# Two of sixteen C products of a state-space layer, made on GpSimd from a copied row instead of on VectorE

## The chip, the cores and the metric

The kernel runs on the 8 cores of one Trainium2 chip. Each core works alone on its own inputs (a batch element and a half of its tokens) and writes its own 128 rows of the result. The metric is device microseconds of the slowest core, as a median over executions. A core has TensorE (PE: matrix products, results into PSUM), VectorE (DVE), ScalarE (ACT), GpSimd (POOL) and the DMA queues, which SyncE (SP) and ScalarE issue. Each engine runs its own instructions in their written order; between engines they wait on semaphores. GpSimd's instructions in this kernel read and write SBUF only; VectorE and ScalarE also read PSUM.

## The reference

A block with two layers. Each layer adds a gated selective state-space part (over a context of 256 tokens, 256 channels, 16 states) and a gated feed-forward part: in layer 0 a mixture of 64 experts with the top 8 chosen, in layer 1 a network with ternary weights. The change is in layer 0's state-space part:

```python
def step(state, xs):
    d_t, B_t, C_t, u_t = xs
    dA = jnp.exp(d_t[..., None] * A)
    state = state * dA + (d_t * u_t)[..., None] * B_t[:, None, :]
    y_t = jnp.einsum('ben,bn->be', state, C_t)
    return (state, y_t)
_, ys = jax.lax.scan(step, state0, xs)
y = jnp.moveaxis(ys, 0, -1)
y = y + D[None, :, None] * u
y = y * jax.nn.silu(z)
...
x = x + jnp.tanh(g_xattn[0]) * _L0_xattn_ref(ctx_1024, _layernorm(x, axis=-1), ...)
x = x + jnp.tanh(g_ffn[0]) * _L0_ffn_ref(_layernorm(x, axis=-1), ...)
```

The step over time is linear for each of the 16 states n by itself, so y is the sum over n of (state n over time) times (row n of C over time).

## The kernel before, in words

The kernel holds channels on the 128 partitions and the two channel halves (h) times 256 tokens along the free side, so one instruction of a state has 128x512 elements. Layer 0's state-space part is a loop over the 16 states k. For each state:

- ScalarE makes the decays exp(delta A) of state k straight into a PSUM bank (`exp_dA`, L479, two instructions); the bank is one of two, so state k+2 waits until the scan of state k has ended.
- TensorE spreads row k of B and of C over all partitions by matrix products with a one-hot matrix, two rows at a time, into PSUM (`spread_B0`, L700; `spread_C0`, L708). ScalarE copies the pair of B rows to SBUF (`copy_B0`, L459).
- GpSimd multiplies delta u with row k of B (`bmul0`, L348). Four buffers `dBu` hold the results. States 0 and 1 are made by VectorE.
- VectorE runs the scan over time (L1049), state into one of three buffers `hs`, and multiplies it with row k of C, read from PSUM (`cmul0`, L1061), into one of three buffers `prod`. Its order is scan k, then product k-1.
- TensorE adds the products of all states in a PSUM bank (`ysum`, L715); it does so in the order of the states.

Between these steps the engines carry other work of the same program. GpSimd makes two pieces of the split expert weights (`rest_of`, L365) after its products of states 9 and 12, and after state 15 it makes silu(z) (L390) and its product with C's last row (`cz`, L393). ScalarE copies `cz` into PSUM (L550); VectorE multiplies state 15 with that (L1067). What follows is one chain: TensorE turns y (L765), VectorE adds it to x and normalises, with ScalarE's square root (L559, behind two table loads) between, TensorE turns the result and runs 34 products that keep it busy (L665) and the router's logits (L789). Then comes the mixture of experts (about 51 to 164 us), in which layer 1's scans are woven in, and last the ternary network.

The order is written out by hand: each engine has its own list of instructions. On GpSimd it is `for k in range(2, DS): bmul0(k)`, with `rest_of` behind the states named in `EARLY_REST`. On ScalarE it is a loop over k that makes the decays of state k+2 first, then the copy of a pair of B rows where k is odd, then other work of that k (at k = 7 `take_proj1`, L441 and L443).

Of the kernel before, what the change touches and what calls it, by code (L numbers as in the profile page):

```python
# [5 lines left out]
P = 128  # L6
# [16 lines left out]
NH = DI // P  # L23
DS = 16
# [35 lines left out]
SUMED = {4: 0, 9: 1, 15: 2}  # L60
STATE = {5 + k + k // 4: k for k in range(DS)}
LOAD_BC = {13: 4, 15: 5, 18: 6, 20: 7}
YACC = {s + NSP: k // 2 - 1 for s, k in STATE.items() if k % 2 and k > 1 and s + NSP < STEPS}


# [25 lines left out]
def flamingo_gated_block(nc, a, out):  # L91
# [6 lines left out]
    with ctx:  # L98
# [124 lines left out]
        def pickrow(n):  # L223

            return onehot[:, n:n + 1].broadcast_to([3 * BC, P])

        S = {}

        def sm(name):
# [27 lines left out]
        def _(sp):  # L257
# [19 lines left out]
            def load_bc(m):  # L277

                if m < NBC:
                    sp.wait_ge(sm(("bmul_done", "bmul_done", "cmul0", "ysum0")[m]), (DS - 2, DS - 2, DS - 1, DS - 1)[m])  # L280
                    sp.wait_ge(sm(("cz_moved", "cz_moved", "y0T_ready", "y0T_ready")[m]), (1, 1, NH, NH)[m])
                else:
                    sp.wait_ge(sm("bmul1_done"), 2 * (m - NBC + 1))
                    sp.wait_ge(sm("cmul1"), m - NBC + 1)
                b = scr_b[2 * m:2 * m + 2].rearrange("n t -> (n t)").unsqueeze(0).broadcast_to([P, 2 * L])
                c = scr_c[2 * m:2 * m + 2].rearrange("n t -> (n t)").unsqueeze(0).broadcast_to([P, 2 * OWN])
                sp.dma_start(Brows[m % NBC], b).then_inc(sm(f"ld_bc{m % NBC}"), 16)
                sp.dma_start(Crows[m % NBC], c).then_inc(sm(f"ld_bc{m % NBC}"), 16)
# [35 lines left out]
        def _(pool):  # L324
# [17 lines left out]
            def bmul0(k):  # L342
# [3 lines left out]
                if k >= NB:  # L346
                    pool.wait_ge(sm("scan_done"), k - NB + 1)
                pool.tensor_tensor(dBu[:, k % NB], du[0], Bs[:, m % 2, k % 2:k % 2 + 1, :].broadcast_to([P, NH, L]),  # L348
                                   ALU.mult).then_inc(sm("bmul_done"), 1)

            def yacc(m):

                pool.wait_ge(sm("cmul1"), m + 1)
                if m:
                    pool.wait_ge(sm("yacc1"), m)
                pool.tensor_tensor(y1[:], y1[:], prod1[m % 2], ALU.add).then_inc(sm("yacc1"), 1)  # L356
# [27 lines left out]

            for k in range(2, DS):
                bmul0(k)
                if k in EARLY_REST:
                    rest_of(*EARLY_REST[k])
            pool.wait_ge(sm("zt_ready"), 1)
# [27 lines left out]
        def _(act_e):  # L417
# [97 lines left out]
            for k in range(DS):  # L515
                if k + 2 < DS:
                    exp_dA(0, k + 2)
                if k % 2 == 1 and k // 2 + 2 < NPAIR:
                    copy_B0(k // 2 + 2)
                if k in (2, 4):  # L520
                    conv_tanh(k // 2 - 1)
                if k == 3:
                    act_e.wait_ge(sm("nmr_ready"), 1)
                    for j in range(NT):
                        ins = A(xn[:, j], xs[:, j], ACT.Identity, scale=rstd[:, j:j + 1], bias=nmr[:, j:j + 1])
                    ins.then_inc(sm("z_ready"), 1)
                if k == 5:
                    act_e.wait_ge(sm("z_ready"), 1)
                    link(A(zt[:], xn[:], ACT.Tanh, scale=0.5))
                    A(zt[:], zt[:], ACT.Identity, bias=1.0).then_inc(sm("zt_ready"), 1)  # L530
                if k == 7:
                    take_proj1()
                if k in EARLY_HI:
                    round_up(*EARLY_HI[k])
                if k == 13:
                    act_e.wait_ge(sm("halfD_ready"), 1)
                    for h in range(NH):
                        ins = A(y1[:, 0, h], us[1][:, h, L - OWN:], ACT.Copy, scale=halfD[:, h:h + 1])
                    ins.then_inc(sm("y1_ready"), 1)
                if k == 13:  # L540
                    act_e.wait_ge(sm("cc0_ready"), NPAIR)
                    A(c15[:, 0], PS[:, 3, L:2 * L], ACT.Copy).then_inc(sm("c15_ready"), 1)
                if k == 14:
                    A(eye2[0:E], ident[0:E, 0:E], ACT.Copy)
                    A(eye2[E:], ident[E:, E:], ACT.Copy).then_inc(sm("eye_ready"), 1)
            clear_first(DA1)
            round_up(EARLY - 1, (0,))
            act_e.wait_ge(sm("cz_ready"), 1)
            act_e.wait_ge(sm("cmul0"), DS - 2)
            A(bank(CZ), cz[:].rearrange("p h t -> p (h t)"), ACT.Copy).then_inc(sm("cz_moved"), 1)  # L550
            round_up(EARLY - 1, (1,))
            act_e.wait_ge(sm("y1_ready"), 1)
# [105 lines left out]
        def _(pe):  # L658
# [44 lines left out]
            def spread_C0(m):  # L703

                if m >= 2:
                    pe.wait_ge(sm("cmul0"), 2 * (m - 1))
                for i in range(2):
                    ins = pe.matmul(PS[:, 2 + m % 2, i * L:(i + 1) * L], pickrow(DS + 2 * m + i), CS[:], start=True, stop=True)  # L708
                ins.then_inc(sm("cc0_ready"), 1)

            def ysum(k):

                pe.wait_ge(sm("cmul0"), k + 1)
                for h in range(NH):
                    ins = pe.matmul(PS[:, Y0, h * L:(h + 1) * L], ident, prod[:, k % 3, h], start=False, stop=(k == DS - 2), skip_group_check=True)  # L715
                ins.then_inc(sm("ysum0"), 1)
# [50 lines left out]
                return ins  # L767

            for h in range(NH):
                pe.wait_ge(sm("cmul0"), DS + h)  # L770
                turn_y(prod[:, (DS - 1) % 3, h], h, True)
            for h in range(NH):
                pe.wait_ge(sm("yg_ready"), h + 1)
# [195 lines left out]
        def _(v):  # L969
# [64 lines left out]
            def scan(ly, k):  # L1034
# [7 lines left out]
                    v.wait_ge(sm("bmul_first"), k + 1)  # L1042

                if ly == 0 and k >= 3:
                    v.wait_ge(sm("cmul0"), k - 2)
                if ly == 1 and k >= 2:
                    v.wait_ge(sm("cmul1"), k // 2)
                decay = PS[:, DA0[k % 2] if ly == 0 else DA1, :]
# [41 lines left out]
            for k in range(DS):  # L1090
                scan(0, k)
                if k == 1:
                    v.wait_ge(sm("rstd_ready"), 1)
                    v.scalar_tensor_tensor(out=nmr[:], in0=mv[:, :, 0], scalar=-1.0, in1=rstd[:], op0=ALU.mult, op1=ALU.mult).then_inc(sm("nmr_ready"), 1)
                if 1 <= k < DS - 1:
                    cmul0(k - 1)
                if k == 5:
                    make_u1()
# [289 lines left out]
```

## Time and profile before

| | |
|---|---|
| median of 3 runs | 187.31 us |
| the runs | 186.93, 187.31, 210.19 us |
| the profiled execution: its time | 187.71 us |
| its span, slowest core | 185.7 us |
| spans of the 8 cores | 184.5 to 185.7 us |
| busy: PE, DVE, ACT, POOL | 175.4, 144.3, 125.5, 100.4 us |
| share of the span | 94%, 78%, 68%, 54% |
| granted TensorE clock, mean | 1.000 of full speed |

The profile is one execution, on its slowest core. Its span runs from the first to the last instruction; its time has 2.0 us more around it. Busy shares are means over stages with different limits. Layer 0's loop over the states lies between 15.5 and 43.4 us.

### The profile page before, as it was taken

To read this page: it belongs to the slowest core of one execution; us is meant where nothing else is said; L and a number is where in the kernel's file an instruction comes from. 1 tells how busy PE (TensorE), PEld (TensorE's weight loads), DVE (VectorE), ACT (ScalarE), POOL (GpSimd) and SP (SyncE) were. 2 spreads that over 40 slices of the span, in tenths; PEclk is the share of its full clock that TensorE was granted. 3 is DMA by queue.
4 is the path that set the end of the run, shared out by engine and by line. 5 is a ranking of instruction groups with operands and counts; after the bars stand their busy time and mean duration, and the time that the engine had idled before them with its cause. 6 is when DMAs were issued, how large, how long until landed. Compare 5 with 4: busy or idle time off the path is not lost.

```text
span 185.7 us, 3304 instructions; the slowest of 8 cores (184.5 to 185.7 us)
## 1 busy us (share of the span) xinstructions
PE 175.4 (94%) x1149; PEld 154.8 (83%) x1149; DVE 144.3 (78%) x256; ACT 125.5 (68%) x248; POOL 100.4 (54%) x94
## 2 busy tenths in 40 slices
PE   4999898969999999999999999999999999999994
PEld 4976666638899999999999999999999999876682
DVE  0589999998574569999489894898948989466993
ACT  2779799889964966888748886935868622432432
POOL 2039789899329975555845858558588020411100
PEclk9999999999999999999999999999999999999999
DMA  6899994041895775149789999998221100000000
GB/s 126 219 314 327 335 328 174 2 113 19 116 319 179 188 247 184 56 51 309 135 200 310 276 244 198 70 304 339 68 56 56 56 4 0 2 0 0 4 0 28
DMA packets 10896, 27.66 MB, mean 149 GB/s; under 512 B 1496, under 2 KB 2680, under 8 KB 10496
## 3 DMA queue, kind: packets, MB, share of 16 engines
q1 hardware_dynamic: 10592, 26.35, 52.4%
q10 hardware_dynamic: 288, 1.10, 2.0%
q8 instruction: 9, 0.15, 0.3%
q14 instruction: 7, 0.06, 0.1%
HBM read 27.29 MB, written 0.16 MB: 148 GB/s over the span
## 4 chain that ended last, share of the span: by engine, by line
PE 79%; DVE 7%; ACT 4%; issue 3%; POOL 2%; DMA 2%; DVEq 0%
PE banks L826 24%; PE banks L837 22%; PE banks L824 12%; PE banks L665 4%; DVE hs L1049 3%; DMA pa<-in_pa 2%; PE banks L715 2%; PE banks L661 2%; PE banks L809 2%; DVE prod L1061 1%; POOL dBu L348 1%; ACT banks L479 1%; PE banks L669 1%; PE banks L765 1%; PE banks L905 1%
## 5 line engine op out<-in xcount | busy, mean ns | idle before, releaser
L365 POOL TENSOR_TENSOR wlo<-rawgu,whi 128x512 fp32r<-128x512 f32 x48 | 61.3, 1300 | 30.1 <-ACT whi L468 30.1
L826 PE MATMUL banks<-xsp,whi 128*128 128x256 f32 x368 | 67.0, 282 | 0.0
L826 PEld LDWEIGHTS banks<-xsp,whi 128*128 128x128 f32 x368 | 57.2, 191 | 0.5
L824 PE MATMUL banks<-xsp,wlo 128*128 128x256 f32 x184 | 55.8, 303 | 0.0
L837 PE MATMUL banks<-rawd,work 128*128 128x256 f32 x192 | 44.9, 379 | 0.0
L1049 DVE TENSOR_TENSOR_SCAN hs<-banks,dBu 128x512 f32<-128x512 f32 x32 | 38.8, 1216 | 1.5
L837 PEld LDWEIGHTS banks<-rawd,work 128*128 128x128 f32 x192 | 34.9, 190 | 3.9
L581 ACT ACTIVATE work<-banks 128x512 f32<-128x512 f32 x24 | 14.3, 596 | 32.6 <-PE banks L826 31.0
L824 PEld LDWEIGHTS banks<-xsp,wlo 128*128 128x128 f32 x184 | 35.1, 191 | 0.5
L1151 DVE SCALAR_TENSOR_TENSOR work<-work,banks 128x512 f32<-128x512 f32 x24 | 16.4, 685 | 17.0 <-ACT work L581 16.9
L479 ACT ACTIVATE banks<-delta,Aneg 128x255 f32<-128x255 f32 x64 | 27.7, 466 | 2.8 <-DVE hs L1049 2.8
L468 ACT ACTIVATE whi<-rawgu 128x512 fp32r<-128x512 f32 x48 | 27.7, 621 | 0.0
L348 POOL TENSOR_TENSOR dBu<-du,B0s 128x512 f32<-128x512 f32 x14 | 17.5, 1272 | 3.4 <-ACT B0s L459 3.3
L356 POOL TENSOR_TENSOR y<-y,prod 128x512 f32<-128x512 f32 x8 | 10.2, 1281 | 13.1 <-DVE prod L1178 13.1
L1152 DVE TENSOR_TENSOR work<-work,banks 128x512 f32<-128x512 f32 x24 | 16.5, 687 | 0.8
L715 PE MATMUL banks<-prod,pb 128*128 128x256 f32 x60 | 15.6, 384 | 1.3 <-DVE prod L1061 1.3
L1159 DVE TENSOR_TENSOR work<-work,banks 128x512 f32<-128x512 f32 x24 | 16.3, 685 | 0.6
L715 PEld LDWEIGHTS banks<-prod,pb 128*128 128x128 f32 x60 | 10.3, 189 | 3.5 <-DVE prod L1061 2.5
L665 PE MATMUL banks<-CS,onehot 96*128 96x256 bf16 x99 | 12.3, 272 | 0.0
L446 ACT ACT_TABLE_LOAD x8 | 10.3, 1283 | 1.3 <-PEq L1382 1.2
L665 PEld LDWEIGHTS banks<-CS,onehot 96*128 96x128 bf16 x99 | 9.6, 98 | 1.6
L1061 DVE TENSOR_TENSOR prod<-hs,banks 128x512 f32<-128x512 f32 x15 | 9.8, 656 | 0.0
(195 smaller groups left out, 205.8 us busy)
## 6 DMA issues: line engine op xcount, KB each, us to landing
rawgu<-in_experts SPq DMA_DIRECT2D x24, 512.0 KB, 9.4
rawd<-in_experts SPq DMA_DIRECT2D x24, 256.0 KB, 8.2
stage<-in_wffn SPq DMA_DIRECT2D x2, 1024.0 KB, 15.7
B0s<-rows_b SPq DMA_DIRECT2D x4, 256.0 KB, 5.9
stage<-in_wffn ACTq DMA_DIRECT2D x1, 1024.0 KB, 14.4
taps<-in_taps SPq DMA_DIRECT2D x1, 640.0 KB, 7.4
cz<-rows_c SPq DMA_DIRECT2D x4, 128.0 KB, 7.6
hs<-rows_b SPq DMA_DIRECT2D x2, 256.0 KB, 6.9
```

What stands on the lines that cost most here:

```text
L348: pool.tensor_tensor(dBu[:, k % NB], du[0], Bs[:, m % 2, k % 2:k % 2 + 1, :].broadcast_to([P, NH, L]), ALU.mult).then_inc(sm("bmul_done"), 1)
L365: pool.tensor_tensor(wlo[:, s % NSP, z], rawgu[:, s % NGU, z], whi[:, s % NSP, z].bitcast(F32), ALU.subtract).then_inc(sm("lo_done"), 1)
L468: A(whi[:, s % NSP, z], rawgu[:, s % NGU, z], ACT.Copy).then_inc(sm("hi_done"), 1)
L479: ins = A(to, delta[ly][:, h, 1:], ACT.Exp, scale=Aneg[:, ly, h, k:k + 1])
L665: pe.matmul(bank(spare)[:, 0:L], pickrow(0), warm, start=True, stop=True)
L715: ins = pe.matmul(PS[:, Y0, h * L:(h + 1) * L], ident, prod[:, k % 3, h], start=False, stop=(k == DS - 2), skip_group_check=True)
L824: pe.matmul(to, l4[:, k, g, f], xsp[:, k, 0], start=(k == 0), stop=False)
L826: ins = pe.matmul(to, h4[:, k, g, f], xsp[:, k, i], start=False, stop=(i == 1 and k == KD - 1))
L837: ins = pe.matmul(PS[:, DOWN, j * D:(j + 1) * D], act[:, s % NACT, t], w3[:, b], start=(s == 0 and b == 0 and j == 0), stop=(s == STEPS - ...
L1049: v.tensor_tensor_scan(hs[:, k % 3 if ly == 0 else k % 2].rearrange("p h t -> p (h t)"), decay, dBu[:, n % NB].rearrange("p h t -> p (h t) ...
L1151: link(v.scalar_tensor_tensor(out=act[:, s % NACT], in0=act[:, s % NACT], scalar=1.0, in1=bank(GATE + s % 2), op0=ALU.add, op1=ALU.mult))
L1152: v.tensor_tensor(act[:, s % NACT], act[:, s % NACT], bank(UP + s % 2), ALU.mult).then_inc(sm("umul_done"), 1)
```

## The change

The products with C of states 3 and 7 (`ON_POOL`) leave VectorE's list. For each, ScalarE copies the row of C from PSUM into a new SBUF tile `crow` (one buffer), and GpSimd multiplies the state with it (`cmul0_pool`). VectorE, TensorE and ScalarE now wait on two counters (`cmul0` and `cmul0_pool`) where they waited on one; the sums of `ysum` keep their order.

```diff
--- before.py
+++ after.py
@@ -60,6 +60,7 @@
 SUMED = {4: 0, 9: 1, 15: 2}
 STATE = {5 + k + k // 4: k for k in range(DS)}
 LOAD_BC = {13: 4, 15: 5, 18: 6, 20: 7}
+ON_POOL = (3, 7)
 YACC = {s + NSP: k // 2 - 1 for s, k in STATE.items() if k % 2 and k > 1 and s + NSP < STEPS}
 
 
@@ -224,6 +225,15 @@
 
             return onehot[:, n:n + 1].broadcast_to([3 * BC, P])
 
+        crow = sb("crow", [P, 1, L])
+
+        def wait_cmul0(eng, n):
+
+            done = [k for k in ON_POOL if k < n]
+            eng.wait_ge(sm("cmul0"), n - len(done))
+            if done:
+                eng.wait_ge(sm("cmul0_pool"), len(done))
+
         S = {}
 
         def sm(name):
@@ -277,7 +287,7 @@
             def load_bc(m):
 
                 if m < NBC:
-                    sp.wait_ge(sm(("bmul_done", "bmul_done", "cmul0", "ysum0")[m]), (DS - 2, DS - 2, DS - 1, DS - 1)[m])
+                    sp.wait_ge(sm(("bmul_done", "bmul_done", "ysum0", "ysum0")[m]), (DS - 2, DS - 2, DS - 1, DS - 1)[m])
                     sp.wait_ge(sm(("cz_moved", "cz_moved", "y0T_ready", "y0T_ready")[m]), (1, 1, NH, NH)[m])
                 else:
                     sp.wait_ge(sm("bmul1_done"), 2 * (m - NBC + 1))
@@ -348,6 +358,14 @@
                 pool.tensor_tensor(dBu[:, k % NB], du[0], Bs[:, m % 2, k % 2:k % 2 + 1, :].broadcast_to([P, NH, L]),
                                    ALU.mult).then_inc(sm("bmul_done"), 1)
 
+            def cmul0_pool(k):
+
+                pool.wait_ge(sm("scan_done"), k + 1)
+                pool.wait_ge(sm("crow_ready"), ON_POOL.index(k) + 1)
+                if k >= 3:
+                    pool.wait_ge(sm("ysum0"), k - 2)
+                pool.tensor_tensor(prod[:, k % 3], hs[:, k % 3], crow[:].broadcast_to([P, NH, L]), ALU.mult).then_inc(sm("cmul0_pool"), 1)
+
             def yacc(m):
 
                 pool.wait_ge(sm("cmul1"), m + 1)
@@ -384,6 +402,8 @@
 
             for k in range(2, DS):
                 bmul0(k)
+                if k - 2 in ON_POOL:
+                    cmul0_pool(k - 2)
                 if k in EARLY_REST:
                     rest_of(*EARLY_REST[k])
             pool.wait_ge(sm("zt_ready"), 1)
@@ -517,6 +537,11 @@
                     exp_dA(0, k + 2)
                 if k % 2 == 1 and k // 2 + 2 < NPAIR:
                     copy_B0(k // 2 + 2)
+                if k in ON_POOL:
+                    wait_cmul0(act_e, k)
+                    if k != ON_POOL[0]:
+                        act_e.wait_ge(sm("cmul0_pool"), ON_POOL.index(k))
+                    A(crow[:, 0], PS[:, 2 + (k // 2) % 2, (k % 2) * L:(k % 2 + 1) * L], ACT.Copy).then_inc(sm("crow_ready"), 1)
                 if k in (2, 4):
                     conv_tanh(k // 2 - 1)
                 if k == 3:
@@ -546,7 +571,7 @@
             clear_first(DA1)
             round_up(EARLY - 1, (0,))
             act_e.wait_ge(sm("cz_ready"), 1)
-            act_e.wait_ge(sm("cmul0"), DS - 2)
+            wait_cmul0(act_e, DS - 2)
             A(bank(CZ), cz[:].rearrange("p h t -> p (h t)"), ACT.Copy).then_inc(sm("cz_moved"), 1)
             round_up(EARLY - 1, (1,))
             act_e.wait_ge(sm("y1_ready"), 1)
@@ -703,14 +728,14 @@
             def spread_C0(m):
 
                 if m >= 2:
-                    pe.wait_ge(sm("cmul0"), 2 * (m - 1))
+                    wait_cmul0(pe, 2 * (m - 1))
                 for i in range(2):
                     ins = pe.matmul(PS[:, 2 + m % 2, i * L:(i + 1) * L], pickrow(DS + 2 * m + i), CS[:], start=True, stop=True)
                 ins.then_inc(sm("cc0_ready"), 1)
 
             def ysum(k):
 
-                pe.wait_ge(sm("cmul0"), k + 1)
+                wait_cmul0(pe, k + 1)
                 for h in range(NH):
                     ins = pe.matmul(PS[:, Y0, h * L:(h + 1) * L], ident, prod[:, k % 3, h], start=False, stop=(k == DS - 2), skip_group_check=True)
                 ins.then_inc(sm("ysum0"), 1)
@@ -767,7 +792,7 @@
                 return ins
 
             for h in range(NH):
-                pe.wait_ge(sm("cmul0"), DS + h)
+                wait_cmul0(pe, DS + h)
                 turn_y(prod[:, (DS - 1) % 3, h], h, True)
             for h in range(NH):
                 pe.wait_ge(sm("yg_ready"), h + 1)
@@ -1042,7 +1067,7 @@
                     v.wait_ge(sm("bmul_first"), k + 1)
 
                 if ly == 0 and k >= 3:
-                    v.wait_ge(sm("cmul0"), k - 2)
+                    wait_cmul0(v, k - 2)
                 if ly == 1 and k >= 2:
                     v.wait_ge(sm("cmul1"), k // 2)
                 decay = PS[:, DA0[k % 2] if ly == 0 else DA1, :]
@@ -1092,7 +1117,7 @@
                 if k == 1:
                     v.wait_ge(sm("rstd_ready"), 1)
                     v.scalar_tensor_tensor(out=nmr[:], in0=mv[:, :, 0], scalar=-1.0, in1=rstd[:], op0=ALU.mult, op1=ALU.mult).then_inc(sm("nmr_ready"), 1)
-                if 1 <= k < DS - 1:
+                if 1 <= k < DS - 1 and k - 1 not in ON_POOL:
                     cmul0(k - 1)
                 if k == 5:
                     make_u1()
```

GpSimd's list, from its products of states 2 and 3 on (`dBu` is the product with B, `wlo` a piece of the expert weights), before:

```order
L348 TENSOR_TENSOR dBu<-du0,B0s 128x512 [waits Bs_ready] x2
L348 TENSOR_TENSOR dBu<-du0,B0s 128x512 [waits scan_done,Bs_ready] x6
L365 TENSOR_TENSOR wlo<-rawgu,whi 128x512 [waits hi_done]
L348 TENSOR_TENSOR dBu<-du0,B0s 128x512 [waits scan_done,Bs_ready] x3
L365 TENSOR_TENSOR wlo<-rawgu,whi 128x512 [waits hi_done]
L348 TENSOR_TENSOR dBu<-du0,B0s 128x512 [waits scan_done,Bs_ready] x3
L390 TENSOR_TENSOR xn<-zt,xn 128x512 [waits zt_ready]
L393 TENSOR_TENSOR cz<-xn,c15 128x512 [waits c15_ready,sz0_ready]
```

and now:

```order
L358 TENSOR_TENSOR dBu<-du0,B0s 128x512 [waits Bs_ready] x2
L358 TENSOR_TENSOR dBu<-du0,B0s 128x512 [waits scan_done,Bs_ready] x2
L367 TENSOR_TENSOR prod<-hs,crow 128x512 [waits ysum0,crow_ready,scan_done]
L358 TENSOR_TENSOR dBu<-du0,B0s 128x512 [waits scan_done,Bs_ready] x4
L367 TENSOR_TENSOR prod<-hs,crow 128x512 [waits ysum0,crow_ready,scan_done]
L383 TENSOR_TENSOR wlo<-rawgu,whi 128x512 [waits hi_done]
L358 TENSOR_TENSOR dBu<-du0,B0s 128x512 [waits scan_done,Bs_ready] x3
L383 TENSOR_TENSOR wlo<-rawgu,whi 128x512 [waits hi_done]
L358 TENSOR_TENSOR dBu<-du0,B0s 128x512 [waits scan_done,Bs_ready] x3
L410 TENSOR_TENSOR xn<-zt,xn 128x512 [waits zt_ready]
L413 TENSOR_TENSOR cz<-xn,c15 128x512 [waits c15_ready,sz0_ready]
```

The product of state 3 stands behind the B product of state 5, that of state 7 behind the B product of state 9; everything that followed still follows, the B products of states 10 and on and `cz` among it.

ScalarE's list at k = 7, from the decays of state 9 on, before:

```order
L479 ACTIVATE banks<-delta0,Aneg 128x255 [waits scan_done]
L479 ACTIVATE banks<-delta0,Aneg 128x255
L459 ACTIVATE B0s<-banks 128x512 [waits bmul_done,bb_ready]
L441 ACTIVATE dtlo<-banks 8x256 [waits proj_done1]
L443 ACTIVATE R0<-banks 32x256 [waits bc_ready0]
```

and now:

```order
L499 ACTIVATE banks<-delta0,Aneg 128x255 [waits scan_done]
L499 ACTIVATE banks<-delta0,Aneg 128x255
L479 ACTIVATE B0s<-banks 128x512 [waits bmul_done,bb_ready]
L544 ACTIVATE crow<-banks 128x256 [waits cmul0_pool,cmul0]
L461 ACTIVATE dtlo<-banks 8x256 [waits proj_done1]
L463 ACTIVATE R0<-banks 32x256 [waits bc_ready0]
```

The copy of C's row for state 7 stands behind the decays of state 9 and the copy of B's rows 10 and 11, and ahead of the two copies of layer 1's projection. That for state 3 stands in the same way behind the decays of state 5 and the copy of B's rows 6 and 7.

## Rows read from the trace of the kernel before

**Rows 1.** Stretches: busy us of PE, PEld, DVE, ACT, POOL, then clock, DMA share
```profile
35.00:40.00 5.00, 3.73 (x19) 2.26 (x16) 5.00 (x7) 4.10 (x10) 5.00 (x5) 1.00 0.39 105
55.00:164.00 109.00, 108.98 (x758) 103.64 (x757) 84.67 (x121) 73.57 (x136) 64.52 (x51) 1.00 0.58 153
```

**Rows 2.** The chain of waits, end of layer 0: start us, us, what
```profile
37.69 2.50 POOL dBu L348 x2
...
41.50 0.75 POOL cz L393
...
43.50 0.43 DVE prod L1067
...
51.30 2.92 PE banks L809 x24
```

**Rows 3.** Waits, 15 to 46 us: total, times, longest
```profile
POOL dBu L348 <- ACT B0s L459: 3.3, 4, 1.2
...
ACT banks L550 <- POOL cz L393: 0.4, 1, 0.4
```

**Rows 4.** Timeline, VectorE: start us, us, line, operation, xcount [idle before <-releaser]
```profile
27.87 1.21 DVE L1049 TENSOR_TENSOR_SCAN hs<-banks,dBu 128x512 f32<-128x512 f32 x1
...
31.30 1.21 DVE L1049 TENSOR_TENSOR_SCAN hs<-banks,dBu 128x512 f32<-128x512 f32 x1
32.43 0.65 DVE L1061 TENSOR_TENSOR prod<-hs,banks 128x512 f32<-128x512 f32 x1
33.01 1.21 DVE L1049 TENSOR_TENSOR_SCAN hs<-banks,dBu 128x512 f32<-128x512 f32 x1
...
42.17 1.21 DVE L1049 TENSOR_TENSOR_SCAN hs<-banks,dBu 128x512 f32<-128x512 f32 x1
...
48.15 0.17 DVE L1115 RECIPROCAL rstd<-rstd 128x2 f32<-128x2 f32 x1 [0.50 <-ACT rstd L559]
```

**Rows 5.** Timeline, GpSimd, same columns as rows 4
```profile
23.07 2.51 POOL L348 TENSOR_TENSOR dBu<-du,B0s 128x512 f32<-128x512 f32 x2 [1.19 <-ACT B0s L459]
26.49 2.51 POOL L348 TENSOR_TENSOR dBu<-du,B0s 128x512 f32<-128x512 f32 x2 [0.92 <-ACT B0s L459]
28.99 1.27 POOL L365 TENSOR_TENSOR wlo<-rawgu,whi 128x512 fp32r<-128x512 f32 x1
30.58 2.50 POOL L348 TENSOR_TENSOR dBu<-du,B0s 128x512 f32<-128x512 f32 x2 [0.32 <-ACT B0s L459]
34.00 1.27 POOL L348 TENSOR_TENSOR dBu<-du,B0s 128x512 f32<-128x512 f32 x1 [0.92 <-ACT B0s L459]
...
41.50 1.28 POOL L393 TENSOR_TENSOR cz<-xn,c 128x512 f32<-128x512 f32 x1
```

**Rows 6.** Timeline, ScalarE, same columns
```profile
29.11 0.87 ACT L479 ACTIVATE banks<-delta,Aneg 128x255 f32<-128x255 f32 x2 [0.20 <-DVE hs L1049]
29.93 0.57 ACT L459 ACTIVATE B0s<-banks 128x512 f32<-128x512 f32 x1
30.53 0.38 ACT L441 ACTIVATE dtlo<-banks 8x256 f32<-8x256 f32 x1
...
40.79 0.36 ACT L542 ACTIVATE c<-banks 128x256 f32<-128x256 f32 x1
...
42.81 0.60 ACT L550 ACTIVATE banks<-cz 128x512 f32<-128x512 f32 x1 [0.41 <-POOL cz L393]
```

**Rows 7.** Page, costliest groups: xcount | busy us, mean ns | idle before
```profile
L365 POOL TENSOR_TENSOR wlo<-rawgu,whi 128x512 fp32r<-128x512 f32 x48 | 61.3, 1300 | 30.1 <-ACT whi L468 30.1
...
L348 POOL TENSOR_TENSOR dBu<-du,B0s 128x512 f32<-128x512 f32 x14 | 17.5, 1272 | 3.4 <-ACT B0s L459 3.3
...
L1061 DVE TENSOR_TENSOR prod<-hs,banks 128x512 f32<-128x512 f32 x15 | 9.8, 656 | 0.0
```

**Rows 8.** Timeline, all engines, start of layer 0's loop, same columns
```profile
16.84 3.81 POOL L348 TENSOR_TENSOR dBu<-du,B0s 128x512 f32<-128x512 f32 x3
...
17.74 0.38 DVE L1094 SCALAR_TENSOR_TENSOR nmr<-mv,rstd 128x2 f32<-128x2 f32 x1
```

## The prediction

> **What bounds the kernel now.** I read the stretches first [rows 1]. From 55 to 164 us TensorE is busy 108.98 of 109.00 us: the mixture of experts is bound by TensorE, and a delay or gain ahead of it passes through it whole. In layer 0's loop the picture is another: from 35 to 40 us VectorE and GpSimd are both busy 5.00 of 5.00 us, ScalarE 4.10, TensorE 3.73. Two engines are full there, so taking work from one and giving it to the other is not free.
>
> The chain of waits says which one ends last [rows 2]. It runs through GpSimd's last two B products, its silu(z) and `cz` (41.50), VectorE's last scan and its product with `cz` (43.50), and on to the experts' first matrix products at 51.30. The reader should see that both engines arrive together: the last scan starts at 42.17 and takes 1.21, so it ends at 43.38 [rows 4]; `cz` ends at 42.78 [rows 5], ScalarE's copy of it starts at 42.81, having waited 0.41 for it, and ends at 43.41 [rows 6]. After that, too, the path hangs on `cz`: VectorE's reciprocal at 48.15 waited 0.50 for ScalarE's square root [rows 4], and ScalarE comes to that from its copy of `cz`, without a pause. So if `cz` is not earlier, nothing is, and if it is later, everything is.
>
> Then GpSimd alone [rows 5]. It runs without a break from 34.00 to `cz`. Its idle time lies ahead of that: 1.19, 0.92, 0.32 and 0.92 us, 3.3 us in all, each time for ScalarE's copy of a pair of B rows [rows 3].
>
> **The change, part by part.**
>
> *VectorE loses two products.* One takes 0.656 us [rows 7], but in sequence the scan after it starts 0.58 later (32.43 to 33.01, [rows 4]). Gain on VectorE: 2 x 0.58 = 1.16 us, if it is not made to wait.
>
> *GpSimd gets two products.* The nearest row is its own B product, same shape, two operands in SBUF, one of them a broadcast row: 1.272 us [rows 7], 1.24 from start to start (six instructions from 34.00 to `cz` at 41.50 are 7.50, of which `cz` waits 0.1 for its neighbour). The two products are 2.5 us more, below the idle 3.3 in sum. What counts is where the idle time lies. The row bears on a rule that speaks against the change: VectorE does such a product in 0.656 us, GpSimd needs 1.9 times as long. The Trainium skill, "GPSIMD Engine Reference", section 4.1, says to leave elementwise work with two inputs to VectorE for that ratio; the trace agrees. Section 3.1 of that page of the Trainium skill gives 2.6 cycles per element, which at 1.2 GHz is an estimate of 1.11 us for 512 elements; by it the four instructions counted below for state 7 would take 4.44 instead of 4.96 and the sum would come to +1.4 instead of +1.9. The trace has the duration, so I take 1.24.
>
> *ScalarE gets two copies.* The nearest row is the copy of C's last row, same shape and source: 0.36 us [rows 6].
>
> *State 3.* GpSimd stands idle 1.19 us before 23.07 [rows 5], waiting for the copy of B rows 6 and 7. The copy of C's row comes right behind that one on ScalarE. It ends 0.36 after the other, so the product can start near 23.07 + 0.36 = 23.4 and the B product of state 6 at 24.7, 1.6 us late. Two B products later the next is ready at 27.2 instead of 26.49, 0.7 late; the idle 0.92 has taken the rest. State 9's B product ends at 29.7 instead of 29.00. The next gap will take that too, as follows, so I cost this product at nothing. Without that cover it would cost the 0.7.
>
> *State 7.* This is the term that decides. On ScalarE the copy of C's row stands behind the decays of state 9, and these wait for the scan of state 7: it ends at 29.08 (27.87 + 1.21, [rows 4]) and the decays start at 29.11 [rows 6]. Behind them comes the copy of B rows at 29.93, and 30.53 is where ScalarE is free for the next. There the C copy goes: 30.53 + 0.36 = 30.89, and with the 0.08 that GpSimd needs after a copy (B copy ends 30.50, product starts 30.58, [rows 5, 6]) the product starts at 30.97. The wait on VectorE's earlier products is met by then. VectorE's saved 0.58 does not bring the scan of state 7 forward by as much, since ScalarE's list, full until here, has the other copy in it and is itself up to 0.1 late.
>
> In front of this product GpSimd idles from 29.7 to 30.97, and everything behind it is held: a queue runs in its order. Behind it come the product itself, the `wlo` piece and the B products of states 10 and 11, four instructions at 1.24, 4.96 us. The B product of state 12 then starts at 30.97 + 4.96 = 35.93; before it started at 34.00 [rows 5]. That is 1.93 late, and from there to `cz` GpSimd has no idle time that could give it back: `cz` starts at 41.50 + 1.93 = 43.43. As a balance of the stretch 29.00 to 34.00: before, 3.72 of work and 1.24 of pauses; now 4.96 of work behind 1.97 in which nothing that was due before can run.
>
> *What VectorE then does.* Its scan of state 10 needs the B product of state 10, ready at 30.97 + 2 x 1.24 + 1.27 = 34.72. Before it started at 33.01 [rows 4], and with the product left out VectorE would be there at about 31.9. So the gain of 1.16 turns into idle time in front of that scan, which becomes 1.75 late. The last scan starts at 42.17 + 1.75 = 43.92 and ends at 45.13. The copy of `cz` ends at 43.41 + 1.93 = 45.34, later, and sets the product of state 15. The waits that TensorE gets are behind these, and its share of the loop has room (3.73 of 5.00, [rows 1]).
>
> **The sum.** +1.93 at `cz`, 0 elsewhere, 0 given back by the stages behind, which are one chain up to 55 us and TensorE-bound after. The profiled execution would take 187.71 + 1.9 = 189.6 us. The median of the runs shown is 0.4 below the profiled one, so against it 187.31 + 1.9 = **189.2 us**, or 1.0% slower. Bounds of the unknown costs: the C copy on ScalarE can hide up to 0.1 of its length behind its neighbours or come 0.1 late, GpSimd's product can take 1.245 or, like its dearest rows, 1.30 [rows 7], over 11 instructions up to 0.6; VectorE may get the scan of state 7 done up to 0.5 earlier than I allow. Together +1.3 to +2.6.
>
> **The rivals.**
>
> *Not slower: GpSimd's pauses hold both products.* The idle 3.3 us are more than 2.5. If the C copy of state 7 landed by 28.9, the chain from 26.49 would be two B products, the product, `wlo`, two B products and the 7.50 to `cz`: 26.49 + 2.50 + 1.24 + 1.24 + 2.48 + 7.50 = 41.45, against 41.50, so no change, 187.3 us. It decides at the start of that product: at 29.0 nothing is lost, each later 0.1 us costs 0.1. Against it: the decays ahead of the copy wait for a scan that ends at 29.08. I give 0.08 to this and the half-way cases down to +0.7.
>
> *A lower TensorE clock.* TensorE is less dense in the loop than before; with its work spread over 1.75 us more I estimate 3.73 x 5.00 / 6.75 = 2.8 busy us in the worst 5, against 3.73 at a clock of 1.00 [rows 1]. If the clock fell to 1.2 GHz and stayed there into the first experts, the products from 51.30 (2.92, [rows 2]) alone would cost 2.9 more, with mine 192.1 us or above. For it speaks nothing in the rows, all of which have 1.00: 0.03.
>
> *VectorE blocked by GpSimd's products.* A tiny VectorE instruction with two SBUF operands takes 0.38 us and ends at 18.12, when GpSimd's product from 16.84 gives way to the next (16.84 + 1.27 = 18.11) [rows 8]; a scan with one operand in PSUM takes 1.21 beside a GpSimd that is never idle [rows 4, 5]. If the scans were held for the length of both new products it would cost 2 x 1.27 = 2.5 more, 191.7 us. [...] 0.02.
>
> **How the numbers follow.** Forecast (+1.3 to +2.6) 0.83; not slower or half 0.08; clock 0.03; blocking 0.02; sizes just outside on either side 0.04. The range is 188.2 to 190.4: it takes in nearly all of the forecast with the runs' scatter of 0.3 and leaves the rivals out. A measurement of this kernel tells about 2%, 3.7 us, from no change. Slower by over that needs +3.7: the clock, the blocking and a little else, 0.05. Faster by over that has no mechanism here, 0.01. Within: 0.94.
>
> **What would show it.** In the changed kernel's trace: GpSimd idle before `prod` of state 3 for about 1.5 us and of state 7 for about 1.3, released by ScalarE's copy of `crow`; the second product at 31.0; `cz` at 43.4; VectorE idle before the scan of state 10, released by GpSimd; ScalarE's copy of `cz` at 44.7; the experts' first products at 53.2; scans still 1.21 and the clock 1.00. It is wrong if `cz` starts before 42.2, if the late start is made up before the experts, or if GpSimd's product with `crow` is not 1.27 us long.

## The result, and the profile after

The changed kernel takes 188.87 us (median of 4 runs, 188.47 to 189.11) against 187.31 us for the kernel before: a ratio of 1.0081, 95% interval 1.0061 to 1.0101. It is slower, by 0.6 to 1.0%, inside the 2% that count as no change. The forecast was 189.2. (Now and then an execution is disturbed, as that of 210.19 us among the runs of before; such ones are left out of every median and ratio here, and with it the median of before would be 187.45.)

The slowest core of the profiled execution is core 1 now and was core 5 before, and the cores come to their first scan at different times (14.3 to 15.5 us before, 14.0 to 14.9 after), ahead of all that the change moves. So I measure from there. **The stretch** below is the time from the first scan of layer 0 to the experts' first product on TensorE, read in every core's timeline. It was 35.61 to 35.63 us on all eight cores and is 37.25 to 37.30 now: 1.66 us longer. What follows the experts' first product took 134.5 to 134.7 us on every core of both. As far as the runs can tell, the whole change of the kernel lies in the stretch, and it can be read there to 0.05 us, where the runs scatter by 0.6.

VectorE's timeline, the first scan, the scans of states 6 and 7, those of states 8 and 9, of state 10, of state 15, and the reciprocal (columns as in [rows 4]):

```profile
14.85 2.34 DVE L1074 TENSOR_TENSOR_SCAN hs<-banks,dBu 128x512 f32<-128x512 f32 x2
...
25.34 1.22 DVE L1074 TENSOR_TENSOR_SCAN hs<-banks,dBu 128x512 f32<-128x512 f32 x1 [0.23 <-POOL dBu L358]
...
27.06 1.22 DVE L1074 TENSOR_TENSOR_SCAN hs<-banks,dBu 128x512 f32<-128x512 f32 x1
...
28.78 2.33 DVE L1074 TENSOR_TENSOR_SCAN hs<-banks,dBu 128x512 f32<-128x512 f32 x2
...
33.92 1.22 DVE L1074 TENSOR_TENSOR_SCAN hs<-banks,dBu 128x512 f32<-128x512 f32 x1 [2.24 <-POOL dBu L358]
...
43.09 1.21 DVE L1074 TENSOR_TENSOR_SCAN hs<-banks,dBu 128x512 f32<-128x512 f32 x1
...
49.15 0.17 DVE L1140 RECIPROCAL rstd<-rstd 128x2 f32<-128x2 f32 x1 [0.51 <-ACT rstd L584]
```

and TensorE's, the experts' first product:

```profile
52.10 0.37 PE L834 MATMUL banks<-xsp,wlo 128*128 128x256 f32 x1
```

52.10 - 14.85 = 37.25. Before the scan of state 10 VectorE is idle for 2.24 us, released by GpSimd's B product; each scan still takes 1.21 or 1.22. This answers [rows 4].

GpSimd's timeline, which answers [rows 5]: the product of state 3, the B products of states 6 to 9, the product of state 7, a piece of expert weights, the B products of states 10 to 12, and `cz`.

```profile
22.75 1.27 POOL L367 TENSOR_TENSOR prod<-hs,crow 128x512 f32<-128x512 f32 x1 [1.53 <-DVE hs L1074]
23.98 4.98 POOL L358 TENSOR_TENSOR dBu<-du,B0s 128x512 f32<-128x512 f32 x4
30.11 1.26 POOL L367 TENSOR_TENSOR prod<-hs,crow 128x512 f32<-128x512 f32 x1 [1.15 <-DVE hs L1074]
31.34 1.27 POOL L383 TENSOR_TENSOR wlo<-rawgu,whi 128x512 fp32r<-128x512 f32 x1
32.57 3.71 POOL L358 TENSOR_TENSOR dBu<-du,B0s 128x512 f32<-128x512 f32 x3
...
42.50 1.27 POOL L413 TENSOR_TENSOR cz<-xn,c 128x512 f32<-128x512 f32 x1
```

All of GpSimd's pauses stand now ahead of the two new products, 1.53 and 1.15 us; from 30.11 to `cz` it has none. The profile names a scan as the releaser of both, but the scan of state 7 ended at 28.28: it was another of the three semaphores, the copy of C's row. ScalarE's timeline shows it (answering [rows 6]): the decays of state 9, the copy of B's rows 10 and 11, the copy of C's row (`crow`), the next, the copy of B's rows 12 and 13, and that of `cz`.

```profile
28.34 0.86 ACT L499 ACTIVATE banks<-delta,Aneg 128x255 f32<-128x255 f32 x2
29.14 0.58 ACT L479 ACTIVATE B0s<-banks 128x512 f32<-128x512 f32 x1
29.61 0.36 ACT L544 ACTIVATE crow<-banks 128x256 f32<-128x256 f32 x1
30.00 0.38 ACT L461 ACTIVATE dtlo<-banks 8x256 f32<-8x256 f32 x1
...
32.80 0.57 ACT L479 ACTIVATE B0s<-banks 128x512 f32<-128x512 f32 x1
...
43.80 0.60 ACT L575 ACTIVATE banks<-cz 128x512 f32<-128x512 f32 x1 [0.47 <-POOL cz L413]
```

The copy of C's row ends at 29.61 + 0.36 = 29.97 and the product starts at 30.11. ScalarE ran without a pause from the decays to it.

The waits, total, times and longest ([rows 3]); the pauses ahead of `dBu` are gone from the list:

```profile
POOL prod L367 <- DVE hs L1074: 2.7, 2, 1.5
...
DVE hs L1074 <- POOL dBu L358: 2.5, 2, 2.2
...
ACT banks L575 <- POOL cz L413: 0.5, 1, 0.5
```

The chain at the end of the stage ([rows 2]) has the same members, each 0.99 to 1.01 later; from the first scan that is 1.63 to 1.65, since core 1 had begun its scans 0.64 earlier.

```profile
38.70 2.50 POOL dBu L358 x2
...
42.50 1.28 POOL cz L413
...
44.49 0.43 DVE prod L1092
...
52.30 2.93 PE banks L834 x24
```

The stretches of [rows 1], the second moved by 2 us: TensorE is less busy in the loop (3.20 of 5.00, 3.73 before), at a clock still of 1.00, and full among the experts as before.

```profile
35.00:40.00 5.00, 3.20 (x16) 2.20 (x16) 5.00 (x7) 4.21 (x9) 5.00 (x6) 1.00 0.13 39
57.00:166.00 109.00, 108.88 (x756) 103.26 (x755) 84.65 (x121) 73.11 (x136) 63.96 (x51) 1.00 0.54 151
```

And of the page's groups, which answer [rows 7], the pieces of weights with 1300 ns, the scans, and the B products, 1267 ns each, with no idle time before them (3.4 us before the change):

```profile
L383 POOL TENSOR_TENSOR wlo<-rawgu,whi 128x512 fp32r<-128x512 f32 x48 | 61.3, 1300 | 30.1 <-ACT whi L488 30.1
...
L1074 DVE TENSOR_TENSOR_SCAN hs<-banks,dBu 128x512 f32<-128x512 f32 x32 | 38.7, 1217 | 3.9 <-POOL dBu L358 2.5
...
L358 POOL TENSOR_TENSOR dBu<-du,B0s 128x512 f32<-128x512 f32 x14 | 17.4, 1267 | 0.0
```

### The profile page after: what moved, and what is told of

Its sections match the earlier page's. It is cut to its first block, busy times and chain, and to the rows that moved or that the text cites. A ratio compares the mean times of both kernels' runs of the same rounds, so it can differ in the third digit from the quotient of the medians.

```text
span 186.7 us, 3336 instructions; the slowest of 8 cores (185.9 to 186.7 us)
## 1 busy us (share of the span) xinstructions
PE 174.3 (93%) x1149; PEld 153.3 (82%) x1149; DVE 143.3 (77%) x254; ACT 125.8 (67%) x250; POOL 102.7 (55%) x96
## 4 chain that ended last, share of the span: by engine, by line
PE 73%; POOL 8%; DVE 6%; ACT 6%; issue 5%; DMA 2%; DVEq 0%; POOLq 0%
PE banks L851 24%; PE banks L862 22%; PE banks L849 12%; POOL dBu L358 5%; PE banks L690 4%; DVE hs L1074 2%; DMA pa<-in_pa 2%; PE banks L834 2%; ACT L466 1%; POOL wlo L383 1%; PE banks L694 1%; PE banks L790 1%; PE banks L930 1%; ACT banks L499 1%; DVE prod L1086 1%
## 5 line engine op out<-in xcount | busy, mean ns | idle before, releaser
L862 PEld LDWEIGHTS banks<-rawd,work 128*128 128x128 f32 x192 | 34.9, 190 | 3.9
L606 ACT ACTIVATE work<-banks 128x512 f32<-128x512 f32 x24 | 14.3, 598 | 32.6 <-PE banks L851 31.0
L358 POOL TENSOR_TENSOR dBu<-du,B0s 128x512 f32<-128x512 f32 x14 | 17.4, 1267 | 0.0
L599 ACT ACTIVATE stage<-stage,rnd,wstat 128x512 f32<-128x512 f32 x12 | 9.7, 805 | 0.0
```

The lines of the kernel that those rows point to most:

```text
L862: ins = pe.matmul(PS[:, DOWN, j * D:(j + 1) * D], act[:, s % NACT, t], w3[:, b], start=(s == 0 and b == 0 and j == 0), stop=(s == STEPS - ...
```

## The experiments

The theory from the prediction: what costs is that C's row for state 7 reaches GpSimd late, with that engine's whole remaining list behind it. Rivals: GpSimd's two products as mere load; ScalarE's copies; the added waits. In each run the stretches of the eight cores agree to 0.08 us; the table has their median. "Behind" is the time from the experts' first product to the end.

| kernel | stretch | behind | median us | ratio to before (95%) |
|---|---|---|---|---|
| before | 35.62 | 134.6 | 187.4 | |
| the change | 37.28 | 134.6 | 188.87 | 1.0081 (1.0061 to 1.0101) |
| only state 3 | 35.46 | 134.6 | 187.34 | 0.9998 (0.9984 to 1.0011) |
| only state 7 | 37.43 | 134.6 | 189.50 | 1.0112 (1.0081 to 1.0142) |
| piece of weights first | 36.08 | 134.6 | 187.59 | 1.0014 (1.0000 to 1.0027) |
| copies early | 35.45 | 134.6 | 186.89 | 0.9978 (0.9964 to 0.9992) |
| load alone | 35.62 | 134.6 | 187.47, one run | |
| copies alone | 36.08 | 134.6 | 187.92, one run | |
| pieces late alone | 36.67 | 134.6 | 188.53, one run | |
| copies early, pieces late | 35.81 | 134.6 | 187.16 | 0.9988 (0.9973 to 1.0003) |
| copies early, pieces split | 34.61 | 135.3 | 186.91 | 0.9989 (0.9962 to 1.0015) |
| pieces split alone | 35.45 | 135.3 | 187.69, one run | |
| the change, pieces split | 35.79 | 135.3 | 188.41, one run | |
| only state 3, copy early | 35.19 | 134.6 | 187.08 | 0.9987 (0.9973 to 1.0001) |

A single run is no verdict: its own scatter is above most of these differences, and none of the ratios leaves the 2% that count as no change. The arguments below rest on the stretch.

**Each product by itself.** `ON_POOL = (3,)`, then `(7,)`:

```diff
-ON_POOL = (3, 7)
+ON_POOL = (3,)
```

> Only the product of state 3 goes to GpSimd. The measure is the stretch from the first scan of layer 0 to the experts' first product on TensorE: 35.62 us before, 37.28 in the change, on every core. Theory (the late product of state 7 pushes GpSimd's list): the wait ahead of the product of state 3 is taken up by GpSimd's later pauses, so the stretch is 35.5, between 0 and 0.2 shorter than before, and the time that of before. Rival (each product costs its share): about 36.45, half of the loss.

> Only the product of state 7 goes to GpSimd. Theory: the whole loss is here, the stretch is 37.2 to 37.3 as in the change (35.62 before), the time about 1.5 us above before. Rival (each product costs its share): about 36.45.

Measured 35.46 and 37.43. State 3 costs nothing and even brings 0.16; state 7 costs it all, 1.81, of which the product of state 3 took 0.15 back in the change. GpSimd's timeline with state 3 alone shows the pauses give way: 1.51 us of wait ahead of the product, none at the B products of states 8 and 10, and the last pause, ahead of state 12, shrunk from 0.92 to 0.56:

```profile
23.53 1.27 POOL L367 TENSOR_TENSOR prod<-hs,crow 128x512 f32<-128x512 f32 x1 [1.51 <-DVE hs L1074]
...
30.91 2.50 POOL L358 TENSOR_TENSOR dBu<-du,B0s 128x512 f32<-128x512 f32 x2
33.98 1.28 POOL L358 TENSOR_TENSOR dBu<-du,B0s 128x512 f32<-128x512 f32 x1 [0.56 <-ACT B0s L479]
```

With state 7 alone the wait ahead of its product is 1.91 us (B products end at 29.34):

```profile
31.24 1.26 POOL L367 TENSOR_TENSOR prod<-hs,crow 128x512 f32<-128x512 f32 x1 [1.91 <-DVE hs L1074]
```

**Filling the wait.** The piece of weights that stood behind the product of state 7 goes ahead of it:

```diff
                 bmul0(k)
+                if k in EARLY_REST:
+                    rest_of(*EARLY_REST[k])
                 if k - 2 in ON_POOL:
                     cmul0_pool(k - 2)
-                if k in EARLY_REST:
-                    rest_of(*EARLY_REST[k])
```

> As the change, but on GpSimd the piece of expert weights that stood behind the product of state 7 now stands ahead of it, in the time in which GpSimd waited 1.15 us for the copy of C's row. Theory: that wait is filled with work, so about 1.2 of the 1.66 come back, the stretch is 36.1, the time about 0.4 above before. Rival (GpSimd's two extra products as mere load, or the added waits on two counters): no difference to the change, 37.28.

Measured 36.08: 1.20 come back, the whole length of the wait, with the same instructions on every engine and the same waits on two counters. The piece runs where GpSimd had been idle, and nothing is idle behind it:

```profile
29.85 1.25 POOL L383 TENSOR_TENSOR wlo<-rawgu,whi 128x512 fp32r<-128x512 f32 x1
31.07 1.26 POOL L367 TENSOR_TENSOR prod<-hs,crow 128x512 f32<-128x512 f32 x1
32.30 3.73 POOL L358 TENSOR_TENSOR dBu<-du,B0s 128x512 f32<-128x512 f32 x3
```

**Copies early.** ScalarE copies C's row one state earlier, and VectorE's product with the other row of that PSUM bank waits for the copy:

```diff
-                if k in ON_POOL:
-                    wait_cmul0(act_e, k)
-                    if k != ON_POOL[0]:
-                        act_e.wait_ge(sm("cmul0_pool"), ON_POOL.index(k))
-                    A(crow[:, 0], PS[:, 2 + (k // 2) % 2, (k % 2) * L:(k % 2 + 1) * L], ACT.Copy).then_inc(sm("crow_ready"), 1)
+                if k + 1 in ON_POOL:
+                    n = k + 1
+                    act_e.wait_ge(sm("cc0_ready"), n // 2 + 1)
+                    if n != ON_POOL[0]:
+                        act_e.wait_ge(sm("cmul0_pool"), ON_POOL.index(n))
+                    A(crow[:, 0], PS[:, 2 + (n // 2) % 2, (n % 2) * L:(n % 2 + 1) * L], ACT.Copy).then_inc(sm("crow_ready"), 1)
...
+                    if k + 1 in ON_POOL:
+                        v.wait_ge(sm("crow_ready"), ON_POOL.index(k + 1) + 1)
```

> As the change, but ScalarE copies C's row one state earlier, ahead of VectorE's product with the other row of the same pair, so that the row is there when GpSimd comes to it. Same load on every engine as in the change. Theory (what costs is that the row comes late, not that GpSimd has more to do): the stretch is 35.5, between 0 and 0.2 shorter than before. Rival (load): 37.28 as in the change. No theory expects VectorE's saved 1.16 us to show, since cz on GpSimd then ends last.

Measured 35.45, with a ratio of 0.9978: both products are on GpSimd and nothing is lost. The product of state 7 follows the B products without a pause:

```profile
26.04 2.50 POOL L358 TENSOR_TENSOR dBu<-du,B0s 128x512 f32<-128x512 f32 x2 [0.82 <-ACT B0s L479]
28.50 1.27 POOL L367 TENSOR_TENSOR prod<-hs,crow 128x512 f32<-128x512 f32 x1
29.72 1.27 POOL L383 TENSOR_TENSOR wlo<-rawgu,whi 128x512 fp32r<-128x512 f32 x1
```

So the loss is the place of the copy, and the load and the added waits, which are all still there, are acquitted a first time. VectorE's saved 1.16 us shows as 0.17 only, since GpSimd, which has the two products, now runs from 26.04 to `cz` without a pause.

**The load alone, the copies alone.** The kernel before with one of the two costs of the change each. For the load, two products of operands that have long been there, into a tile that nobody reads; for the copies, ScalarE's two instructions at their places in the change, VectorE waiting for them but multiplying from PSUM as before:

```diff
                 bmul0(k)
+                if k in (5, 9):
+                    pool.tensor_tensor(scrap[:, k // 9], du[0], us[0], ALU.mult)
...
+                if k in (3, 7):
+                    act_e.wait_ge(sm("cmul0"), k)
+                    A(crow[:, 0], PS[:, 2 + (k // 2) % 2, (k % 2) * L:(k % 2 + 1) * L], ACT.Copy).then_inc(sm("crow_ready"), 1)
...
+                    if k in (3, 7):
+                        v.wait_ge(sm("crow_ready"), (3, 7).index(k) + 1)
```

The first part is one kernel, the other two are the other.

> The kernel before, with two more 128x512 products on GpSimd at the places of the change, from operands that have long been there into a scrap tile that nobody reads; VectorE keeps all products. Theory (GpSimd's pauses of 3.3 us hold 2.5 us of work that need not wait): the stretch is 35.6 to 35.8. Rival (GpSimd's load is what costs): 37 or so.

> The kernel before, with ScalarE's two copies of C's rows 3 and 7 at their places in the change, and VectorE waiting for them, but VectorE making all products from PSUM as before; nothing reads the copies. Theory (ScalarE's extra work is not what costs): at most 0.25 longer, 35.6 to 35.9. Rival (ScalarE's list, full there, is the cost): 36.5 or above.

The load alone costs 0.00: 35.62. GpSimd carries 2.5 us more inside its 3.3 us of pauses:

```profile
28.78 1.26 POOL L391 TENSOR_TENSOR scrap<-du,u 128x512 f32<-128x512 f32 x1
30.01 1.26 POOL L368 TENSOR_TENSOR wlo<-rawgu,whi 128x512 fp32r<-128x512 f32 x1
31.24 3.85 POOL L351 TENSOR_TENSOR dBu<-du,B0s 128x512 f32<-128x512 f32 x3
```

The copies alone cost 0.46, above the 0.25 that I had allowed: a miss. The pauses ahead of the B products of states 8 and 12 grew from 0.92 to 1.14 and 1.16:

```profile
26.54 2.52 POOL L351 TENSOR_TENSOR dBu<-du,B0s 128x512 f32<-128x512 f32 x2 [1.14 <-ACT B0s L462]
...
34.29 1.27 POOL L351 TENSOR_TENSOR dBu<-du,B0s 128x512 f32<-128x512 f32 x1 [1.16 <-ACT B0s L462]
```

The B products of state 8 start 3.65 us after those of state 6 (3.42 before). But this is not the price of the copies, for the kernel has a delay that the change has not: here VectorE waits for them. Its product of state 7 starts 1.33 us after the scan ahead of it, for 1.13 in [rows 4], and its product of state 3 likewise:

```profile
29.62 1.22 DVE L1055 TENSOR_TENSOR_SCAN hs<-banks,dBu 128x512 f32<-128x512 f32 x1
30.95 0.69 DVE L1069 TENSOR_TENSOR prod<-hs,banks 128x512 f32<-128x512 f32 x1
```

With that the scan of state 9 comes 0.45 later, counted from the first scan, nearly the whole of the 0.46. VectorE and GpSimd are late by the same, so this run does not price the copies. What they cost can be read where VectorE does not wait for them, at the start of ScalarE's copy of B rows 12 and 13, counted from the first scan: 17.86 before, 17.69 with state 3 alone, 18.11 with state 7 alone, 17.95 in the change, and 17.44 with state 3 alone and its copy early, in a pause of ScalarE (the last run below). Each copy at its place in the change puts these rows 0.25 later, and state 3's product off VectorE puts them 0.42 sooner: 17.86 - 0.42 + 2 x 0.25 = 17.94. In the change GpSimd comes to the product that needs them at 20.18 only, so there it costs nothing.

**Is `cz` on GpSimd what VectorE's gain waits for?** The two pieces of weights of step 0 leave GpSimd's list ahead of `cz`:

```diff
-                if k in EARLY_REST:
-                    rest_of(*EARLY_REST[k])
...
-            for s in range(1, EARLY):
+            for s in range(0, EARLY):
                 rest_of(s)
```

> C's rows copied one state earlier as in the kernel before this one in the study, and GpSimd's two pieces of expert weights of step 0 moved from its list ahead of cz to behind it, so that GpSimd has ahead of cz as many instructions as before the change. Theory (cz on GpSimd ends last, so VectorE's saved 1.16 us shows once GpSimd is relieved): the stretch is 34.7 to 34.9 (35.62 before), 0.7 to 0.9 shorter, the time about 186.6. It costs nothing behind, as GpSimd idles 3.15 us there. Rival (VectorE's products are not what the stretch hangs on, or the pieces come too late for the experts): 35.4 or above.

> The kernel before, with only the two pieces of expert weights of step 0 moved behind cz on GpSimd; VectorE keeps all products. Theory (VectorE and GpSimd end together, so relief of one alone is worth nothing): the stretch stays 35.6. Rival (GpSimd alone ends last): up to 1 shorter.

Both missed, by about 1 us: 35.81 for 34.7 to 34.9, and 36.67 for 35.6. `cz` started 24.94 us after the first scan in the one with early copies (26.01 before) and VectorE's product with it at 27.06 (28.01 before), so the loop had gained its 0.95; it was lost between there and the experts. The timeline of the kernel with the late pieces alone shows where, GpSimd's pieces first, then VectorE's two normalising instructions:

```profile
46.02 3.78 POOL L365 TENSOR_TENSOR wlo<-rawgu,whi 128x512 fp32r<-128x512 f32 x3
...
47.98 1.97 DVE L1075 TENSOR_SCALAR xn<-pb,mv,rstd 128x256 f32<-128x256 f32 x2
```

They take 1.97 us together, 0.74 in the kernel before and in the change. GpSimd's three pieces, 1.26 apart, run from 46.02 to 49.80; VectorE's pair ends at 49.95, 0.15 behind the last of them. Before the change, GpSimd was through with its pieces 0.66 us ahead of VectorE's pair.

**The pieces split.** Still none ahead of `cz`; four pieces ahead of the split of x, the last two behind it, so that GpSimd is idle while VectorE normalises:

```diff
-            for s in range(1, EARLY):
+            for s in range(0, EARLY - 1):
                 rest_of(s)
             pool.wait_ge(sm("xhi_ready"), 1)
             pool.tensor_tensor(xsp[:, :, 1], xT, xsp[:, :, 0].bitcast(F32), ALU.subtract).then_inc(sm("xlo_ready"), 1)
+            rest_of(EARLY - 1)
```

> As the kernel with early copies and late pieces (35.80), but of GpSimd's six pieces of expert weights behind cz only four run ahead of the split of x; the last two, of step 2, stand behind it, so that GpSimd is idle while VectorE normalises. There, the two normalising instructions took 1.94 us, against 0.74 before. Theory (they were held by GpSimd's pieces, the rest of the mechanism being as told): they take 0.74 again and the stretch is 34.7, 0.9 shorter than before, the time about 186.5. Rival (the pieces are needed earlier by the experts, or ScalarE holds the stretch): 35.5 or above.

> The same order of GpSimd's pieces, but VectorE keeps all products and there are no copies. Theory (VectorE and GpSimd end together before, so relief of GpSimd alone is worth nothing; the 1.05 us that the same without this split lost was the held normalising): the stretch is 35.6. Rival (the late pieces themselves cost): 36.2 or above; rival (GpSimd alone ends last): 35.0 or below.

> The change as it was, with its late copies, and with the same order of GpSimd's pieces. Theory: the wait ahead of the product of state 7 stays, but two pieces fewer stand behind it, 2.5 us of work, so most of the 1.66 comes back and the late B product of state 10 remains: 35.8 to 36.1. Rival (the wait is the whole of it, whatever stands behind): 37.28.

(The first on top of the early copies, the second on the kernel before, the third on the change.) The stretches came within 0.15 of what was expected, each on the short side: 34.61, 1.01 shorter than before; 35.45 with VectorE unrelieved; 35.79 for the change. The pair of instructions takes 0.73 again. So most of VectorE's 1.16 is there to be had, once GpSimd is relieved too, and relieving GpSimd alone brings 0.17. But the time did not follow (186.91 for an expected 186.5 in the first): behind the stretch all three lost 0.7 us. In the first of them GpSimd's last two pieces now lie beside the router, and a VectorE instruction of 128x2 that took 0.16 takes 1.22:

```profile
50.39 2.55 POOL L383 TENSOR_TENSOR wlo<-rawgu,whi 128x512 fp32r<-128x512 f32 x2
...
51.73 1.22 DVE L1167 SCALAR_TENSOR_TENSOR rsm<-rsm 128x2 f32<-128x2 f32 x1
```

The second piece starts at 51.65 and ends at 52.94, VectorE's instruction starts at 51.73 and ends at 52.95. The router is late by that, its result holds GpSimd's next piece, and TensorE waits for it among the experts, where it had not waited before:

```profile
56.13 0.36 PE L849 MATMUL banks<-xsp,wlo 128*128 128x256 f32 x1 [0.51 <-POOL wlo L383]
```

That is 0.51 of the 0.7; the other 0.2 I did not trace. A split that avoids both places was not tried.

**State 3 alone, copied early:**

> Only the product of state 3 on GpSimd, with the early copy and nothing else moved. Theory: ahead of state 9 GpSimd is free again in time, VectorE's scans lead by 0.58 and the stretch is 35.2 to 35.3, 0.3 to 0.4 shorter than before. Rival (cz ends last, GpSimd's list from 34 us on has no pause): 35.45 as with the late copy.

Measured 35.19, as expected, and 0.43 shorter than before. VectorE has one product less and GpSimd one more, and yet `cz` starts 0.43 sooner after the first scan (25.58 for 26.01): ScalarE no longer waits 0.20 for the scan of state 7 before the decays of state 9 [rows 6], and the copies of B's rows that GpSimd waits for come sooner, that of rows 12 and 13 by 0.42. So of the kernels with an unchanged "behind" this one has the shortest stretch, and moving the second product as well gives most of the gain back (35.45). By the time the two can't be told apart: their ratios, 0.9987 with 1 in its interval and 0.9978 (0.9964 to 0.9992), overlap.

## Why the prediction was right, and where it was off

*What bounds.* Right: VectorE and GpSimd end together. Relieving GpSimd of two pieces brought 0.17 where VectorE kept its products, and 0.84 (35.45 to 34.61) where it had given two away. But `cz` hangs on more than GpSimd's own load: with state 3 alone, copied early, GpSimd had more to do and `cz` came 0.43 sooner.

*GpSimd's product, 1.24 from start to start.* Right: 1.23 (30.11 to 31.34) and 1.27 long. The estimate of 1.11 us from the Trainium skill's figure ("GPSIMD Engine Reference", section 3.1), by which the sum would have been +1.4, is not what the trace has.

*State 3 costs nothing, its wait taken up by later pauses.* Right for GpSimd, shown by itself; that it brings 0.16 was not in the sum. The wait was 1.53 for an expected 1.5.

*VectorE's gain of 1.16.* Too large: ahead of the scan of state 10 it had 0.77 of it. The late B product of state 6, behind the product of state 3, held the scan of state 6 for 0.23, and VectorE lost 0.42 in all ahead of that scan. It did not show in the time, since VectorE then stood idle for 2.24 us anyway.

*State 7, the term that decides.* The mechanism is shown by four runs: it costs all by itself, work put into its wait comes back one for one, an earlier copy removes it, and load without the wait costs nothing. The size was off. Counted from the first scan, the product was to start at 30.97 - 15.49 = 15.48 and did at 30.11 - 14.85 = 15.26, 0.22 sooner. Two steps made that. I put the copy of C's row where the next instruction starts, 0.60 behind the start of the copy of B's rows [rows 6]; it started 0.47 behind, overlapping it, while the copy of `dtlo` that stands in the row does not. And the decays of state 9 started 13.49 after the first scan, not 13.62, as they also did with state 3 alone (with state 7 alone it was 13.63): with state 3's product off VectorE the scan of state 7 had ended in time. The bounds had room for it, the sum had not. A handover of 0.14 for 0.08 took a little back. From there 4.92 for 4.96 and 7.47 for 7.50. Together 1.64 at `cz` for 1.93, 1.66 in the stretch.

*The rest passes through whole.* Right: "behind" is 134.6 in both. The median moved by 1.56, and 1.9 had been forecast; 1.66 / 187.31 = 0.9%, within the measured interval.

*ScalarE's copies.* I took them as 0.36 of waiting at one place. That each puts the B rows behind it 0.25 later was left out of the sum. The forecast was spared it: VectorE's relief puts them 0.42 sooner, and GpSimd comes to the product with B row 12 over 2 us after ScalarE has begun to copy them.

*The rivals.* GpSimd's pauses do hold both products, as the first rival had it, but only for work that need not wait. Its point of decision (the copy landing by 28.9) is what the early copy brings about, and the stretch was 35.45, 0.17 below that of before, where the rival had said no change. TensorE's clock stayed at 1.00. VectorE was not held in the loop. The experiments met that mechanism behind the loop, on instructions that the prediction had not looked at.

## What to carry to other kernels

Before work is moved to an engine with idle time, ask for each piece when its operands land and what stands behind it in that engine's list: 2.5 us of ready work cost nothing in 3.3 us of pauses, and one product of 1.26 us that kept GpSimd waiting for 1.91 cost 1.81. Copy the operand early, and the loss is gone; put ready work ahead of it, and 1.20 of 1.66 come back. Where two engines end together, the receiver is soon the limit: one product moved with an early copy made the stretch 0.43 shorter, two made it 0.17 shorter, and two with GpSimd relieved of as much 1.01.

## What the runs showed of the hardware

Some of VectorE's small instructions, which lay beside one of GpSimd's, ended only as that ended. A 128x2 instruction with two operands in SBUF took 1.22 us for 0.16, ending 0.01 after GpSimd's piece; the pair of normalising instructions, with one tensor operand in SBUF and the result in SBUF, took 1.97 for 0.74. Scans and products with one operand in PSUM ran at 1.21 and 0.65 beside a GpSimd that was never idle. The Trainium skill, "SBUF — State Buffer", section "Who interferes with whom", says so of instructions with two SBUF inputs beside a GpSimd that reads SBUF, and of those in a two-port mode, which `tensor_scalar` can enter; the one that comes second is held for the whole of the other. The traces agree, as the second of the pair shows in the kernel with the late pieces alone:

```profile
48.47 1.33 POOL L365 TENSOR_TENSOR wlo<-rawgu,whi 128x512 fp32r<-128x512 f32 x1
48.59 1.35 DVE L1075 TENSOR_SCALAR xn<-pb,mv,rstd 128x256 f32<-128x256 f32 x1
```

It starts 0.12 after GpSimd's piece and ends 0.14 after it, 1.35 us for 0.41 before. That the pair ran in such a mode no run shows. I had asked for such holding in the loop alone, and that cost two of the experiments their gain: a piece of work that moves on GpSimd must be checked against what VectorE does at its new place.
